# Six layers written out in sequence instead of a loop over layers on the engines

### What is the reference?

```python
DEPTH, HEADS, DIM_HEAD, WINDOW = 6, 16, 64, 32

def attn_layer(x, Wqkv, qs, ksc, Wo):
    q, k, v = (sh(t) for t in jnp.split(x @ Wqkv, 3, -1))
    q, k = l2norm(q) * qs, l2norm(k) * ksc
    # rotary tables on q and k, then softmax over a window of 32 keys back
    out = local_attention(q, k, v)
    return out.transpose(0, 2, 1, 3).reshape(b, n, INNER) @ Wo

def ffn_layer(x, g, bln, W1, b1, W2, b2):
    xn = (x - mu) / jnp.sqrt(var + 1e-05) * g + bln
    a, gate = jnp.split(xn @ W1 + b1, 2, -1)
    return a * jax.nn.gelu(gate, approximate=False) @ W2 + b2
```

### Which lines change?

The layer loop on the engines becomes a loop in the program that writes the kernel, so that the layer's code is emitted six times and the layer number is a constant. The two phases get the layer's number in their names, since each buffer and semaphore is now made six times, one after the other.

```diff
 def gated_ffn(nc, env, a, layer, kind):
-    ph = Phase(nc, kind + "_gated")
+    ph = Phase(nc, f"{kind}_gated{layer}")
...
 def local_attention(nc, env, a, layer):
-    ph = Phase(nc, "local")
+    ph = Phase(nc, f"local{layer}")
...
         def layers1():
-            with nc.Fori(0, LAYERS) as layer:
+            for layer in range(LAYERS):
                 local_attention(nc, env, a, layer)
                 gated_ffn(nc, env, a, layer, "L1")
             add_stream(nc, env)
```

### Where does the old version spend its time?

How to read it: one execution, slowest core, us unless ns; L and a number is a source line. 1 busy time by engine, 2 the same in 40 slices (tenths; PEclk the granted TensorE clock), 3 DMA queues, 4 the chain that set the end, 5 groups by cost and what they waited for, 6 DMA issues and landing times. The chain is left out here.

```text
span 4869.7 us, 153128 instructions
## 1 busy us (share of the span) xinstructions
PE 4274.2 (88%) x50692; PEld 2794.5 (57%) x50694; DVE 3812.1 (78%) x9246; ACT 3566.7 (73%) x13078; POOL 3203.4 (66%) x4063
## 2 busy tenths in 40 slices
PE   6949899988999889998899979998899986677775
PEld 3426566664666646665566646666466664444433
DVE  4779899965999569993899839996599955777488
ACT  6938788974889658884788838887488865777335
POOL 2512399974999569993899929997399952322162
PEclk8969999998999999999899989999999998888986
DMA  2000000000000000000000000000000000000000
GB/s 58 0 19 0 5 2 0 0 19 6 2 0 0 19 7 1 0 0 21 5 0 0 1 24 2 0 0 19 6 2 0 0 19 1 0 0 0 1 27 18
DMA packets 36457, 34.77 MB, mean 7 GB/s; under 512 B 11591, under 2 KB 31301, under 8 KB 35141
## 3 DMA queue, kind: packets, MB, share of 16 engines
q1 hardware_dynamic: 36164, 31.14, 2.2%
HBM read 29.03 MB, written 2.10 MB: 6 GB/s over the span
## 5 line engine op out<-in xcount | busy, mean ns | idle before, releaser
L2479 ACT ACTIVATE local_prob<-ps,local_shift_by 128x128 f32<-128x128 f32 x3072 | 1081.2, 379 | 10.0 <-DVE local_shift_by L2559 9.9
L2407 POOL TENSOR_TENSOR local_qk<-local_qk,local_rsin 128x512 f32<-128x512 f32 x768 | 969.8, 1274 | 57.7 <-DVE local_rsin L2584 57.7
L2414 POOL TENSOR_TENSOR local_qk<-local_qk,local_inv 128x512 f32<-128x512 f32 x768 | 794.4, 1046 | 125.9 <-ACT local_inv L2498 125.3
L2718 PE MATMUL ps<-local_wqkv,local_xsT 128*128 128x512 f32 x1536 | 831.2, 627 | 50.5 <-DVE local_rsin L2584 24.9
L2421 POOL TENSOR_TENSOR local_prob<-local_prob,local_rs 128x512 f32<-128x512 f32 x768 | 792.4, 1044 | 12.6 <-DVE local_rs L2566 12.6
L2479 ACT ACTIVATION_READ_ACCUMULATOR local_prob<-ps,local_shift_by 128x1 f32 x3072 | 673.3, 219 | 0.0
L2573 DVE TENSOR_TENSOR local_qk<-ps,local_cos_t 128x512 f32<-128x512 f32 x768 | 525.3, 684 | 95.3 <-ACT local_sq L2487 92.9
L2559 DVE TENSOR_REDUCE local_shift_by<-ps 128x4 f32<-128x512 f32 x768 | 524.6, 683 | 83.6 <-PE ps L2794 83.6
L2584 DVE TENSOR_TENSOR local_rsin<-ps,local_sin_t 128x256 f32<-128x256 f32 x1536 | 572.1, 414 | 0.0
L2487 ACT ACTIVATE local_sq<-ps 128x512 f32<-128x512 f32 x768 | 467.2, 608 | 101.2 <-PE ps L2718 78.3
L2591 DVE TENSOR_REDUCE local_ss<-local_sq 128x8 f32<-128x512 f32 x768 | 513.1, 669 | 4.9 <-ACT local_sq L2487 4.9
(11 more groups left out here) (332 smaller groups left out, 8849.1 us busy)
## 6 DMA issues: line engine op xcount, KB each, us to landing
local_wqkv<-L_ffn_Wqkv SPq DMA_DIRECT2D x7, 1536.0 KB, 6.7
local_wo<-L_ffn_Wo SPq DMA_DIRECT2D x7, 512.0 KB, 7.3
out<-quantised_res SPq DMA_DIRECT2D x8, 256.0 KB, 2.3
local_w<-L_ffn_W SPq DMA_DIRECT2D x6, 341.0 KB
L_cross_decay<-c_decay SPq DMA_DIRECT2D x1, 1024.0 KB, 12.0
local_w<-L_ffn_W SPq DMA_DIRECT2D x12, 64.0 KB
load_raw<-L_ffn_w SPq DMA_DIRECT2D x8, 64.0 KB, 2.1
local_b<-L_ffn_b SPq DMA_DIRECT2D x24, 0.5 KB
```

Of the source, the lines that this page charges most:

```text
L2407: nc.gpsimd.tensor_tensor(qk[w][:, j, :, :], qk[w][:, j, :, :], rsin[j % 2][:, :, :], ALU.add).then_inc(rot_ready, 1)
L2414: nc.gpsimd.tensor_tensor(qk[w][:, j, :, :], qk[w][:, j, :, :], bcast(inv[:, w, 8 * j:8 * j + 8].unsqueeze(2), [P, 8, LH]), ALU.mult).then ...
L2479: last = nc.scalar.activation(prob[w][:, g, j, :], ps[:, 4 + g % 2, j * P:(j + 1) * P], ACT.Exp, bias=shift_by[:, w, h:h + 1], accum_out=s ...
L2718: nc.tensor.matmul(proj_bank(j), xsT[w][:, :], wqkv[:, 512 * j:512 * j + 512], start=True, stop=True).then_inc(proj_ready, 1)
```

### What were the times without the change?

| what | value |
|---|---|
| median of 3 runs | 4875.21 us (4873.07 to 4876.48) |
| the profiled execution, its own time | 4871.57 us |
| its span in the profile | 4869.7 us |
| instructions in the span | 153128 |
| TensorE busy | 4274.2 us (88%) |
| VectorE busy | 3812.1 us (78%) |
| ScalarE busy | 3566.7 us (73%) |
| GpSimd busy | 3203.4 us (66%) |
| mean granted TensorE clock | 0.937 of full speed |
| instruction queues | 293 packets, 3.63 MB |

### Faster or slower?

The edit hardly moved the run time (-0.19%).

| what | changed kernel | before |
|---|---|---|
| median of 20 runs | 4866.83 us (4861.18 to 4870.94) | 4875.67 us (4867.57 to 4881.96) |
| ratio | 0.9981, 95% interval 0.9974 to 0.9988 | |
| the profiled execution, its own time | 4867.70 us | 4871.57 us |
| its span | 4865.9 us | 4869.7 us |

The change gains 8.8 us (0.18%), about half of the 17 us forecast, and the time lies 0.8 us above the range. Each profile is one execution, and that of before lay 4.1 us under its median, so the two spans differ by less than the medians do.

The account below looks back on a forecast made before the run. The layers, nearly all TensorE work, were taken to fill the span untouched, so gain lay only in the seams: 5 x 3.3 = 16.5 us off the kernel before (4875.67 us), giving 4858 us, range 4848 to 4866 us.

Parts of the forecast that it names:

- The seams: Between layers, where every engine waits: going back to the loop's head costs 2.9 to 3.6 us, 5 x 3.3 = 16.5 us gained.
- No cost inside a layer: Inside the six layers: longer code fetched as it runs costs nothing; at most a microsecond or two gained per layer.
- The shortness of the first pass: Layer one: it already runs code never run before, yet was taken as the shortest of six (573.0 to 576.1 us).
- The strongest way to the other side: Some twenty inner-loop entries and exits per layer wait half a microsecond more: 50 us, ending near 4909 us; slower: chance 0.04.
- The range: Whole kernel's time: 4848 to 4866 us around 4858 us; faster by over 0.2% had chance 0.84.

Follow-up runs that it names:

- the two re-spaced kernels: Six written-out layers with small instructions added per layer against the kernel before: on TensorE alone 4859.25 us, ratio 0.9963; with waits on ScalarE too 4859.62 us, 0.9969.
- the repeat: The changed kernel unaltered, run again against the kernel before on the same chip as the kernel with TensorE's and ScalarE's code shifted: 4866.38 us, ratio 0.9982.

### Why was the prediction half right?

**The seams: right.** The forecast took the branch back over a layer to cost 3.3 us in each of the five seams, 16.5 us in sum. The traces show 3.5 us and 17.4 us: a seam fell from 4.2 to 4.9 us to 1.17. That it is the branch, and not the layer number in a register, was shown twice: with six loops of one turn, so that the register stays but nothing branches back, the seams took 1.37 to 1.67 us and the kernel 4862.8 us; with two layers per turn the seams inside a turn took 1.1 us and those between turns still 4.9 to 5.0. What the engines wait for is most likely code: four packets of it arrived during a seam of the kernel before, and four between two turns of two layers, but none in a seam of the changed kernel. This agrees with what the Trainium skill says in "Runtime: NRT & Kernel Launch", section "Instruction fetch mechanics": code is prefetched in sequence, and a taken branch to a target outside the prefetched window waits for a fetch.

**No cost inside a layer: wrong, and this is the step that failed.** It was argued that the layer's body stays as it was, and that the first pass through the loop, over code never run before, was the shortest of the six, so that fresh code costs nothing. It was not even the shortest: the third pass took 572.95 us (1736.46 to 2309.41), the first 572.99 (579.29 to 1152.28). The measured outcome, 8.8 us gained where the seams alone give 17.4, comes from two things inside the layers.

First, copies of the same code don't run alike. The inner loop of local attention took 318.3 to 318.4 us in every layer while all six shared one copy. Written out, three of the copies are slower, by 0.5, 1.3 and 2.1 us in one profile and 0.5, 1.3 and 1.0 in another; the sum over six layers is 4.05 and 3.0 us. In layer five's copy TensorE's first weight load of a turn begins 820 ns after the branch, with all that it waits for long done, against 566 ns in the first layer; in the other profile it was 673 ns, with the same code, so the size is not fixed by the program. For two of the three copies the place of the code was shown to be the cause: 49 small instructions added on TensorE per layer, so that every layer's code there begins a whole number of 256 instructions after the last, brought them to 318.3 us, and the whole kernel to 4859.3 us, 7.6 us below the changed kernel. The third slow copy, layer three's, stayed at 319.7 us, also with ScalarE's code re-spaced. There VectorE's stream stands for 147 ns instead of 47 ahead of one operation in every turn, and a turn is 93 ns longer; wherever layer three's loop was fast, the 47 ns were back. That makes VectorE's code the likely cause, but no run moved it alone. What about the place matters is not known: the one loop kept as a loop, and moved by a count of its instructions to the slowest copy's position within 256, stayed fast.

Second, the fills of the layers took 405.4 and 404.9 us in sum in two profiles of the changed kernel, against 401.5 in the kernel before. They go with the granted clock (0.86 in a fill of 65.8 us, 0.80 in one of 68.4). The same sum was 401.1 us in the kernel with its loop kept and moved, 401.7 with two layers per turn, 404.4 with six loops of one turn, and 401.1 and 401.5 in the two re-spaced kernels. The medians bear out that some such sum is lost in the changed kernel: from 17.4 us of the seams its slow loops take 4.05 and 3.0, which leaves 13.4 and 14.4, and 8.8 and 9.6 were measured, so 4.6 to 4.8 us more are missing. In the two re-spaced kernels the seams and the one slow loop leave 16.1, and 17.7 and 16.4 were measured: nothing is missing. That the missing time lies in the fills rests on the profiles, one or two for each kernel, and why it goes with the form of the kernel was not shown: the re-spaced kernels also put small matmuls into the fills, and nothing here separates these from the changed timing. The shortness of the first pass, on which the forecast leaned, was this same effect: in the seven other profiles, with the same code up to there or nearly so, its fill was 67.2 to 67.5 us instead of 65.8. So one layer's fill also changes with hardly a change of code.

By the first profile: -17.4 for the seams, +4.05 for the loops, +4.0 for the fills, +2.1 for the feed-forward phases and the seam ahead of them, and small rests of -0.4 make the stack of layers 7.6 us shorter. In the second profile of the changed kernel the feed-forward phases give only +0.2, so that term is not firm. Outside the stack the first profile is 3.7 us longer than that of the kernel before, 0.9 ahead of it and 2.9 behind it (823.2 against 820.3 us, at a clock of 0.81 against 0.83), which is why the two spans differ by only 3.8 us; no cause was shown for that. By the medians the kernel is 8.8 us shorter, and 9.6 in the repeat.

**The strongest way to the other side** was that new code makes each entry and exit of an inner loop wait, 50 us in all. It did not come true: from the end of the fill to the end of the loop's first turn the six layers took 411.7 us in sum against 411.4 before. The loops lost 3 to 4 us, but by halts in every turn and not by a wait at entry.

**The range** of 4848 to 4866 us allowed no loss of more than 8 us after the sum, and the loss was 8.6 (17.4 - 8.8): the sum had no term for it.

### What carries over to other kernels?

A loop over a long body costs its branch back once per turn, here 3.2 to 3.9 us with all engines drained (3.2 by the six loops of one turn, 3.8 to 3.9 with two layers per turn); read it from the same seam without the branch, and multiply. Then don't book it whole: tight inner loops that are copied land in other places, and each copy's time has to be compared in the trace, since 0.04 to 0.22 us more per turn, in a dozen turns, eats a good part. Where a few copies are slow, moving the code by some dozens of harmless instructions is a cheap trial, on the engine whose stream halts in the trace ahead of the operation that comes late.

### What did the runs show of the hardware?

- The branch at the end of TensorE's inner loop takes 208 or 215 ns as a rule, and the next instruction that TensorE's sequencer runs starts 266 to 273 ns after the branch began. On GpSimd, ScalarE and VectorE the same branch takes 40 to 74 ns.
- The instruction streams halt at spots that move when the code moves, here measured against the second layer of the kernel before: on ScalarE for 86 ns, on VectorE for 98 to 115, on GpSimd for 62 to 88, on TensorE for 25 to 57 and in layer five's copy for 213 ns (57 in another execution). Many of these halts cost nothing that shows, since loops with them also took 318.3 us; those of TensorE in layer five and of VectorE in layer three come with a longer turn each time.
- Code arrives in packets of 16 KB on one queue and of 8 KB on the other. The loops of local attention fetched none from their third turn to the last but one (746 to 1000 us in the first layer, before and after the change), and the written-out kernel needed fewer packets in all: 254 against 293 with the branches back.
- The same fill of a layer took 65.6 to 66.3 us at a granted clock of 0.86 or 0.87 of 2.4 GHz, 66.9 to 67.6 at 0.82 to 0.85, and 68.3 or 68.4 at 0.79 or 0.80.
